# Five boundaries between the gather stages of a graph network, each rebuilt as one pipelined stage

**Trace summary.** How to read it: one execution, slowest core, us unless ns; L and a number is a source line. 1 busy time by engine, 2 the same in 40 slices (tenths; PEclk the granted TensorE clock), 3 DMA queues, 4 the chain that set the end, 5 groups by cost and what they waited for, 6 DMA issues and landing times. The chain is left out here.

```text
span 4053.8 us, 61160 instructions
## 1 busy us (share of the span) xinstructions
PE 2640.9 (65%) x11768; PEld 1731.4 (43%) x11769; DVE 2813.2 (69%) x8787; ACT 1018.7 (25%) x3417; POOL 2397.6 (59%) x2213
## 2 busy tenths in 40 slices
PE   1666655648546567254656726988988768888883
PEld 0444444437424333242333413555555545555541
DVE  5655555533447678644656865999998678999997
ACT  0222222211100000110000013556553234444541
POOL 1888888860577774247777535776660065555541
PEclk9777777769768888666877867999999879999996
DMA  6999999974456665045555516888882045555551
GB/s 239 172 178 175 173 169 174 175 136 119 153 169 186 188 186 125 25 144 164 183 185 180 128 35 216 266 267 269 261 254 51 25 141 147 156 157 149 153 133 41
DMA packets 342715, 653.76 MB, mean 161 GB/s; under 512 B 67767, under 2 KB 189475, under 8 KB 341410
## 3 DMA queue, kind: packets, MB, share of 16 engines
q0 software_dynamic: 153600, 335.68, 36.2%
q1 hardware_dynamic: 184572, 298.48, 23.2%
q10 hardware_dynamic: 4294, 16.83, 1.0%
HBM read 519.60 MB, written 132.35 MB: 161 GB/s over the span
## 5 line engine op out<-in xcount | busy, mean ns | idle before, releaser
L1507 DVE TENSOR_TENSOR acc<-acc,psum 128x264 f32 (+2 forms) x1664 | 805.6, 484 | 53.3 <-PE psum L1396 40.7
L734 POOL DMA_INDIRECT sums<-acc,index x416 | 648.0, 1558 | 152.0 <-issue 109.9
L1266 POOL DMA_INDIRECT gat_e_got<-table,src_u x416 | 398.1, 957 | 259.5 <-PE psum L1396 141.9
L1266 POOL DMA_INDIRECT gat_b_got<-table,src_u x416 | 410.8, 988 | 229.0 <-POOLq L968 102.5
L1396 PE MATMUL psum<-gat_got,gat_hot 128*128 128x512 f32 (+1 forms) x1664 | 507.2, 439 | 35.5 <-issue 17.7
L1266 POOL DMA_INDIRECT gat_got<-table,src_u x416 | 409.4, 984 | 180.4 <-PE psum L1396 88.4
L1266 POOL DMA_INDIRECT gat_a_got<-table,src_u x416 | 406.4, 977 | 134.2 <-issue 96.0
L1396 PE MATMUL psum<-gat_b_got,gat_b_hot 128*128 128x258 f32 x832 | 305.9, 477 | 202.8 <-DVE gat_b_got L1484 196.9
L1396 PE MATMUL psum<-gat_a_got,gat_a_hot 128*128 128x264 f32 x832 | 317.2, 493 | 179.9 <-DVE gat_a_got L1484 175.2
L1396 PEld LDWEIGHTS psum<-gat_got,gat_hot 128*128 128x128 f32 x1664 | 281.7, 196 | 262.4 <-issue 233.0
L795 PE MATMUL psum<-equal,hot_w 128*128 128x128 f32 x832 | 185.7, 393 | 314.0 <-DVE hot_w L758 314.0
(11 more groups left out here) (469 smaller groups left out, 5108.4 us busy)
## 6 DMA issues: line engine op xcount, KB each, us to landing
ids_rows<-src_ids SPq DMA_DIRECT2D x104, 256.0 KB
hot_tab<-ones_d SPq DMA_DIRECT2D x104, 256.0 KB
gat_a_hot<-hot_tab SPq DMA_DIRECT2D x52, 512.0 KB
gat_b_hot<-hot_tab SPq DMA_DIRECT2D x52, 512.0 KB
gat_hot<-hot_tab SPq DMA_DIRECT2D x52, 512.0 KB
gat_e_hot<-hot_tab SPq DMA_DIRECT2D x52, 512.0 KB
sums<-zero ACTq DMA_DIRECT2D x8, 1664.0 KB, 18.2
dst_r<-dst_rows SPq DMA_DIRECT2D x104, 128.0 KB
```

What stands on the lines that cost most here:

```text
L734: pool.indirect_dma_start(sums[j], bass.IndirectOffsetOnAxis(ap=index[:, s, j:j + 1], axis=0), val[:, s, j * D:(j + 1) * D], None, compute ...
L1266: pool.indirect_dma_start(got[:, tile % RING, :], None, table[C], bass.IndirectOffsetOnAxis(ap=src_u[:, tile:tile + 1], axis=0),).then_inc ...
L1507: V.tensor_tensor(sums, sums, sums_of(tile % SLOTS)[:, 0:R], ALU.add).then_inc(ran.sem, 1)
```

**Starting point.**

| | before |
|---|---|
| median of the runs | 4059.71 us |
| profiled execution's own time | 4055.59 us |
| its span | 4053.8 us |
| busy: PE / DVE / ACT / POOL | 65% / 69% / 25% / 59% |
| mean granted TensorE clock | 0.824 |
| bytes moved by DMA | 653.76 MB, 161 GB/s |

**Task.**

```python
x = _layernorm(x + segment_sum(w[:, None] * x[src], dst) @ W0.T + b0)        # weighted sums
# second layer: two attention passes, 4 heads of 64 and 1 head of 256, with self-loops on 625 nodes
h = relu(_layernorm(gat(x, W1, heads=4) + b1, g, b))
x = _layernorm(x + gat(h, W2, heads=1) + b2)
# third: 8 heads of 64, divided per head, then an output matrix and elu
x = _layernorm(x + elu(gat8(x, W3) @ Wo + bo))
# fourth: 8 heads of 32, with edge features
x = _layernorm(x + gat_e(x, W4, edge_attr) + bias)
```

**Change tried.**

- `edge_phase` loads `x` and the first weight early and makes `xw` = x @ W0 for all 25 blocks with transposes and matmuls on PE and copies on ACT. `scatter_phase` adds up rows of `xw` in place of rows of `x`. Two of the four partial sums start from `x` and from the bias `b0` in place of zeros, so that the four sums added up are the layer's sum with its residual.
- `between(prev, L, ...)` takes the place of the finishing stage and of `project`. The blocks form groups (2, 3, 5, 5, 5, 3, 2; 9, 8, 8 after the eight-head layer). DVE finishes group g+1 and takes its statistics, then normalises group g in place; PE transposes and multiplies; ACT copies; SP stores. A root is taken for each group: on ACT, or after the eight-head layer by three Newton steps on DVE.
- The two small matmuls for the attention columns are joined to the weight's own matmuls as extra columns. The gain, bias and ReLU of the inner layer norm go from DVE to ACT's copy out of PSUM. The biases `b2` and of the last layer are added to `x` on DVE at the start of the `attend_phase` of those layers. The output bias becomes a bf16 matmul of three parts.
- `last_layer_nodes` works in six groups with a lag of one, and stores each group.

No boundary has work on GpSimd. Loops over blocks are unrolled. The core of the diff:

```diff
-        def edge_phase(src_f, dst_in, edge_w):
+        def edge_phase(src_f, dst_in, edge_w, zero, xw):
                     def _(act):
-                        for k in range(ACCS):
-                            for half in sums[k].rearrange("(h p r) d -> h p (r d)", h=2, p=P):
-                                act.dma_start(half, zero[:, :]).then_inc(zeroed.sem, 16)
                         act.dma_start(x[:, 0:NB - 1, :], ...)
                         act.dma_start(x[0:LAST, NB - 1, :], ...)
+                        act.dma_start(sums[0][0:N_NODES, :]..., t["x"]...).then_inc(zeroed.sem, 16)
+                        act.dma_start(sums[1]..., t["b0"]...broadcast_to(...)).then_inc(zeroed.sem, 16)
+                        for k in range(2, ACCS):
+                            for half in sums[k].rearrange("(h p r) d -> h p (r d)", h=2, p=P):
+                                act.dma_start(half, zero[:, :]).then_inc(zeroed.sem, 16)
+                        for n in range(NB + 1):
+                            if n < NB:
+                                copy_in(n)
+                            if n >= 1:
+                                rows_out(n - 1)
                     def _(pe):
-                        pe.wait_ge(consts.sem, consts.at(1))
-                        pe.wait_ge(counted.sem, counted.at(1))
-                        PE.matmul(psum[:, 0, 0:NB], ones[:, :], cnt[:, :], ...)
+                        pe.wait_ge(x_in.sem, x_in.at(32))
+                        for n in range(NB + 1):
+                            if n < NB:
+                                turn_x(n)
+                            if n >= 1:
+                                project_x(n - 1)
+                            if n == 3:
+                                pe.wait_ge(consts.sem, consts.at(1))
+                                pe.wait_ge(counted.sem, counted.at(1))
+                                PE.matmul(psum[:, 0, 0:NB], ones[:, :], cnt[:, :], ...)
+                        pe.wait_ge(xw_made.sem, xw_made.at(NB))
                         pe.wait_ge(tiled.sem, tiled.at(1))
...
+        def between(prev, L, ed_tab, parts_2):
+            groups = bounds((9, 8, 8) if OUT else (2, 3, 5, 5, 5, 3, 2))
...
+                        def finish(g):
+                            a, b = groups[g]
+                            if FIRST:
+                                dve.wait_ge(slot_in[i].sem, ...)
+                                step(V.tensor_tensor(part[:, i, 0:2, 0:m, :], part[:, i, 0:2, 0:m, :], part[:, i, 2:4, 0:m, :], ALU.add))
+                                V.tensor_tensor(x[:, a:b, :], part[:, i, 0, 0:m, :], part[:, i, 1, 0:m, :], ALU.add).then_inc(fresh.sem, 1)
+                            elif affine:
+                                ...
+                            moments(step, rows, a, b, bn).then_inc(varied.sem, 1)
+                        def norm(g):
+                            a, b = groups[g]
+                            dve.wait_ge(rooted.sem, rooted.at(g + 1))
+                            inverse_of_root(step, a, b)
+                            for n in range(a, b):
+                                normalise(rows, n).then_inc(normed.sem, 1)
+                        if OUT:
+                            for i in range(NB + LAG + 3):
+                                if i + 2 < NB:
+                                    scale(i + 2)
+                                if i < NB:
+                                    clip(i)
+                                if 1 <= i <= NB:
+                                    add_exp(i - 1)
+                                    step(moments(step, x, i - 1, i, bn))
+                                    for a, b in groups:
+                                        if b == i:
+                                            inverse_root_by_newton(step, a, b)
+                                if LAG <= i < NB + LAG:
+                                    normalise(x, i - LAG).then_inc(normed.sem, 1)
+                                if LAG + 3 <= i:
+                                    part_rows(i - LAG - 3)
+                        else:
+                            finish(0)
+                            for g in range(len(groups)):
+                                if g + 1 < len(groups):
+                                    finish(g + 1)
+                                norm(g)
+                                if g == 0 and not FIRST:
+                                    attention_columns()
...
+                        def project(n):
+                            pe.wait_ge(copied.sem, copied.at(n + 1))
+                            if n >= 2:
+                                pe.wait_ge(rows_ready.sem, rows_ready.at(n - 1))
+                            for half in range(2 if WD > BANK else 1):
+                                to = ...
+                                for c in range(KC):
+                                    ins = PE.matmul(to, x_t[:, n % 2, c * P:(c + 1) * P], w_sb[:, c, of], start=c == 0, stop=c == KC - 1)
+                            ins.then_inc(produced.sem, 1)
...
         def attend_phase(L, ed_tab, parts_2):
+                        if BASED:
+                            dve.wait_ge(hstore.sem, hstore.at(16))
+                            for g in range(NB // G):
+                                V.tensor_tensor(x[:, g * G:(g + 1) * G, :], x[:, g * G:(g + 1) * G, :],
+                                                bias[:, :].unsqueeze(1).broadcast_to([P, G, D]), ALU.add)
-        first_layer_nodes()
-        attention_layer(gat_a, lambda n: row(x, n), False)
-        loop_layer_nodes(gat_a, residual=False)
-        attention_layer(gat_b, lambda n: row(node_rows, n), True)
-        loop_layer_nodes(gat_b, residual=True)
-        attention_layer(gat_8, lambda n: row(x, n), False)
-        out_project_nodes(gat_8)
-        attention_layer(gat_e, lambda n: row(x, n), False)
+        attention_layer(None, gat_a)
+        attention_layer(gat_a, gat_b)
+        attention_layer(gat_b, gat_8)
+        attention_layer(gat_8, gat_e)
         last_layer_nodes(gat_e)
```

More of the change, by code:

```diff
@@ new lines, in project_x @@
+                        def project_x(n):
+                            pe.wait_ge(x_copied.sem, x_copied.at(n + 1))
+                            if n >= 2:
+                                pe.wait_ge(xw_made.sem, xw_made.at(n - 1))
+                            for c in range(KC):
+                                ins = PE.matmul(psum[:, 3 + n % 2, 0:D], x_t[:, n % 2, c * P:(c + 1) * P], w_sb[:, c, :],
+                                                start=c == 0, stop=c == KC - 1)
+                            ins.then_inc(x_sent.sem, 1)
@@ L658, in scatter_phase, with root_of, inverse_of_root @@
-        def scatter_phase(src_f, dst_in, edge_w):
+        def root_of(a, b):
+            return A.activation(rstd[:, a:b], stats[:, a:b, 1], ACT.Sqrt, bias=eps_col[:, :])
+        def inverse_of_root(step, a, b):
+            var, r, u = stats[:, a:b, 1], rstd[:, a:b], root_t[:, a:b]
+            step(V.reciprocal(r, r))
+            step(V.tensor_tensor(u, r, r, ALU.mult))
+            step(V.scalar_tensor_tensor(u, var, EPS, u, ALU.add, ALU.mult))
+            step(V.tensor_scalar(u, u, -0.5, 1.5, ALU.mult, ALU.add))
+            step(V.tensor_tensor(r, r, u, ALU.mult))
@@ new lines, in inverse_root_by_newton @@
+        def inverse_root_by_newton(step, a, b):
+            v, r, u = root_v[:, a:b], rstd[:, a:b], root_t[:, a:b]
+            step(V.tensor_scalar_add(v, stats[:, a:b, 1], EPS))
+            step(V.tensor_scalar(r.bitcast(I32), v.bitcast(I32), -0.5, float(0x5f3759df), ALU.mult, ALU.add))
+            for _ in range(3):
+                step(V.tensor_tensor(u, r, r, ALU.mult))
+                step(V.tensor_tensor(u, u, v, ALU.mult))
+                step(V.tensor_scalar(u, u, -0.5, 1.5, ALU.mult, ALU.add))
+                step(V.tensor_tensor(r, r, u, ALU.mult))
@@ new lines, in moments, with normalise, bounds @@
+        def moments(step, rows, a, b, bn):
+            for n in range(a, b):
+                ins = V.bn_stats(bn[:, n - a, :], rows[:, n, :])
+            step(ins)
+            for n in range(a, b):
+                ins = V.bn_aggr(stats[:, n, :], bn[:, n - a, :])
+            return ins
+        def normalise(rows, n):
+            return V.tensor_scalar(rows[:, n, :], rows[:, n, :], stats[:, n:n + 1, 0], rstd[:, n:n + 1], ALU.subtract, ALU.mult)
+        def bounds(sizes):
+            assert sum(sizes) == NB
+            return [(sum(sizes[:g]), sum(sizes[:g + 1])) for g in range(len(sizes))]
@@ L855, in scatter_phase @@
                 sig.phase_ends(n)
[L857 to L861, removed]
+        def between(prev, L, ed_tab, parts_2):
+            (own_ready, fresh, scaled, m_turned, m_copied, m_produced, taken, exped, tab_made, attended,
+             varied, rooted, normed, turned, copied, produced, rows_ready, parted) = signals(
```

(144 more changed lines are left out.)

626 lines of the change are left out of this document (243 added, 383 removed).

**After the run.** Faster: a run takes 4.2% less time than it did.

The kernel after takes 3888.88 us (median of 4 runs, 3885.58 to 3889.61), the kernel before 4055.56 us in the same job (4050.66 to 4069.85). The ratio is 0.9575, interval 0.9554 to 0.9596. The profiled execution took 3889.61 us, and its span is 3887.7 us at a mean granted clock of 0.823 (before 0.824).

A forecast was written before the change was run, and what follows sets the result against it. The prediction took each of the five boundaries to be bound by little more than its busiest resource: 675 us becomes 405, a gain of 270, less 20 and 5 given back, leaves 245, so about 3815 us, range 3755 to 3880.

The forecast's parts named there:

- 270 us from the five boundaries: All five boundaries, on the path without gathers: together 675 us becomes 405, a gain of 270 us.
- 25 given back elsewhere: Losses outside the boundaries: 20 us in the edge phase, 5 for biases moved to the starts of two passes.
- boundary 2: Second boundary: 68 us for 137, keeping some 55 of DVE's 90 us.
- boundary 1: First boundary: loses most of PE's 130 us; about 16 MB through DMA takes 65 to 80 us, 85 with ends.
- each boundary should cost little more than its busiest resource: All five boundaries: once engines no longer work through the blocks in sequence, the busiest resource nearly sets the time; 675 becomes 405.
- Boundary 3: Third boundary: PE's 61 us and a start, 72 us for 139.
- 114 us of DVE and over 100 of PE in lockstep, so 130: Fourth boundary, behind the eight-head layer: both engines' work stays and runs in lockstep, 130 us for 174.
- the charge of 20 us for the edge phase: Edge phase: xw on PE ahead of count matmul and transposes, ACT's copies behind its DMA issues; 20 us lost.
- The way to a slower kernel that the prediction named: ACT's queue full, lockstep at old pace: boundaries give 40 us, edge phase grows 80, 4100 us; chance of slower 0.02.

**Why the prediction was right in direction and too low.**

The prediction was 3815 us (3755 to 3880) for a kernel that took 4055.56 before; 3888.88 was measured. It counted on 270 us from the five boundaries and on 25 given back elsewhere. Measured were 225 from the boundaries, 57 given back by the edge phase and the scatter, and 1 by the passes. Two terms hold the miss: boundary 4 took 178.7 us where 130 was forecast, and the edge phase 50.9 us more where 20 was charged.

**The main cause of the measured gain.** Boundaries 1, 2, 3 and 5 became shorter by 229.5 us in all (162 to 80, 137 to 64, 138 to 79 and 63 to 48 us); boundary 4 and the edge phase took part of that back. Where it was tried, most of it is not overlap between groups. With boundaries 2 and 3 run in one group of 25 blocks, so without that overlap, they lost only 15.6 of the 132.2 us that they had gained, and the kernel took 3905.96 us. (One group also has less to do on VectorE, 14.1 us in both; with that the overlap may hold some 30 us, an estimate.) The larger part came with the rest of the change. In boundary 2 VectorE's busy time fell from 90 to 50 us; the share of the unrolled loops and of GpSimd's missing hand-overs was not measured apart. For boundary 1, the largest single gain, this split was not tried.

**Right: "each boundary should cost little more than its busiest resource", in four of five.** Forecast were 85, 68, 72 and 50 us for boundaries 1, 2, 3 and 5; measured were 79.9, 63.7, 78.5 and 47.9.

- Boundary 1 was said to lose PE's work and to be bound by its transfers. PE's busy time fell from 130 to 39 us, as the product with the first weight is made in the edge phase now, and DMA is its busiest resource, at 0.69 and 215 GB/s, in the forecast's 200 to 260.
- Boundary 2 was said to lose VectorE's multiplies by the gain, its additions and its copies, and the stretching of its operations by GpSimd. The timeline of the kernel before shows that stretching (start us, length us): a multiply on GpSimd between two operations of VectorE that it overlaps, then a multiply and an addition at different times.

```profile
1641.93 3.68 DVE L1727 TENSOR_TENSOR acc<-acc,gat_a_inv  x1 [0.70 <-DVE stats L656]
1644.22 3.58 POOL L1702 TENSOR_TENSOR acc<-acc,gat_a_own_w  x1
1645.85 3.30 DVE L1729 TENSOR_TENSOR acc<-acc  x1 [0.24 <-DVE acc L1727]
1651.85 2.33 POOL L1702 TENSOR_TENSOR acc<-acc,gat_a_own_w  x1
1658.83 1.49 DVE L1729 TENSOR_TENSOR acc<-acc  x1 [0.24 <-DVE acc L1727]
```

  The addition takes 3.30 us beside GpSimd and 1.49 us where GpSimd has ended; GpSimd's multiply takes 3.58 us where VectorE's multiply is still running and 2.33 us at the other place. The Trainium skill, in "SBUF — State Buffer", section "SBUF: two separate sides", says that the two engines share a pair of ports as a lock: where an operation of VectorE has two inputs in SBUF and GpSimd's reads SBUF too, the one that starts first holds it for its whole instruction while the other waits. This trace agrees: GpSimd's multiply ended 2.19 us after VectorE's multiply (1647.80 and 1645.61), and the addition 1.35 us after GpSimd's multiply (1649.15), each near its own time of 2.33 and 1.49 us.

- Boundary 3 was put at PE's 61 us and a start; PE is its busiest engine (55 of 78.5 us).

**Wrong: "114 us of DVE and over 100 of PE in lockstep, so 130".** This step of the forecast for boundary 4 cost the most. The busy times were right (111 and 114 us measured), but lockstep was taken for overlap. Two in-order engines that each wait for the other within one turn add up, here 2.2 us of VectorE from its clip to its normalise and 3.7 to 5.3 us of PE from there to its next product. In a turn VectorE clipped block i and, 1.8 us later, normalised an older block; PE waited for that older block before it made the product of block i+1 that VectorE's next clip waited for. So a turn took 6 to 7.6 us, and the boundary 178.7 us against 174.3 before. With the normalise alone put ahead of the clip, and one block later, a turn took 3.84 us, the boundary 134.1 us (at a granted clock of 0.88, in place of 0.83), close to the 130 forecast, and the kernel 3845.75 us (ratio 0.9494, 0.9451 to 0.9536, against 0.9575, 0.9554 to 0.9596). It could have been read from the order in the diff: what VectorE does late in a turn is what PE needs before it can go on to the product for VectorE's next turn.

**Wrong: the charge of 20 us for the edge phase.** The place was right (ACT's copies behind its DMA issues, and the count matmul behind those), the size was not: the scatter started 50.9 us later. The forecast had one row for it, the issue that held ACT's queue for 32.32 us before, and did not ask what the new transfers read. The bytes on ACT's queue are the same as before, 16.83 MB, but one transfer, which writes the bias into a partial sum, read one 1 KB row of DRAM 3,328 times. The DMA engines moved 73 GB/s at 86% busy during it, and ACT's queue was held for 53.18 us. With that row read from SBUF, the scatter started 25.9 us earlier, about half of the 50.9, and the kernel took 0.9504 (0.9466 to 0.9542) of the time before. With the zeroing put behind ACT's copies alone, it started 18.0 us earlier (0.9538, 0.9510 to 0.9566, an interval that overlaps the one of the change itself). With both it started 38.4 us earlier (0.9480, 0.9452 to 0.9508).

**The sum.** With the normalise moved, the bias row read from SBUF and the zeroing put behind ACT's copies, all three together, the kernel took 3802.02 us, beside a before of 4065.73 us, a ratio of 0.9366 (0.9336 to 0.9396); the forecast was 3815, or 0.941 of the time before. The five boundaries then take 401.9 us, where 405 was forecast, and the scatter starts 13.4 us later than before, where 20 was charged. So the sizes of the other terms hold, and the miss lies in these two. The way to a slower kernel that the prediction named, a full queue on ACT and lockstep at the old pace, came in part: the edge phase grew by 51 us in place of 80, and one boundary had the lockstep.

**Open.** The last 12.5 us of the edge phase lie in a round trip of small stores through DRAM, which takes 26.6 us beside the zeroing and took 12.8 before; no run took the two apart. The scatter itself took 6.5 us more (803.8 after 797.3). With six edits that left it alone it took 798.6 to 805.1, so part of that may be the spread between executions; no cause was found.

**What to carry to other kernels.**

When two in-order engines hand blocks to each other, write down one turn of both and look for a ring: the sum of busy times per turn is the price as long as anything done late in a turn is wanted early in the other's same turn, and one more block of lag with the consumer's input made first breaks it. Price a transfer by what it reads as well as by its bytes, and look at what else stands behind its issue on the same engine. When stages are fused, what drops out can be worth far more than the overlap that gave the idea (here undoing the groups cost 15.6 of 132.2 us in two boundaries), so price the two apart.

**What the runs showed of the hardware.**

- A transfer that read one 1 KB row of DRAM 3,328 times was slow: 73 GB/s at 86% DMA busy while it ran, and 297 GB/s at 76% in the first 30 us of the same stretch when a copy in SBUF was read, with the same bytes and packets on the queue. It isn't DRAM as a source alone: in the 22 us before, when all of `x` was read from there, the DMA engines moved 313 GB/s. A transfer of the same shape from different rows of DRAM was not run.
- DMA issues on a loaded queue held the engine that issued them: ACT for 53.18 us (29.84 us with the faster transfer in front), with its copies behind them.
- Small stores were slow to issue on SP's queue while the zeroing of ACT's queue was under way: 17.82 us and 9.49 us for the same few rows, in two runs, and 0.55 us in the kernel before, with the DMA engines 26% busy there (55 to 75 us).
- In the ring PE alternated between 1.08 and 2.02 us for the same four matmuls, about the ratio of the two clock levels, 2.4 and 1.2 GHz. The granted clock was 1.00 in the turn with 1.08 us and 0.68 in the turn with 2.02 us, and PE had stood idle for 2.3 us ahead of both; over the boundary it was 0.83. With the ring broken PE was busy for 48 of 54 us, and the granted clock of that stretch was 0.97. Over the boundary PE's busy time fell from 113.71 to 100.57 us for the same 475 instructions.
